# Another order of the same steps on four engines: tile 1 most of a layer behind tile 0, first-layer weight copies ahead of the bit rounding

**Trace summary.** The page is one execution under the profiler, slowest core; times in us unless marked ns, Lnnn a source line. Parts: engine busy times, 40 slices in busy tenths (PEclk is TensorE's granted clock), DMA queues, the critical chain, the costliest instruction groups (busy, mean ns, idle before and its releaser), DMA issues.

```text
span 184.6 us, 2190 instructions; the slowest of 8 cores (182.9 to 184.6 us)
## 1 busy us (share of the span) xinstructions
PE 141.2 (77%) x801; PEld 108.7 (59%) x801; DVE 91.1 (49%) x196; ACT 67.1 (36%) x139; POOL 64.1 (35%) x69
## 2 busy tenths in 40 slices
PE   0438999998799500999949868184949899999993
PEld 0437688855386300788727627054736778999881
DVE  0021116468462359605085386989692755642321
ACT  3151361546436696000740212065583461112210
POOL 4005540375482057201061134142574956201200
PEclk9999999999999965589996996969987999999999
DMA  5999999133331203300003030302337300000011
GB/s 174 295 275 342 346 321 335 46 114 119 115 92 35 90 0 99 101 0 0 0 0 99 0 99 4 99 9 91 99 114 181 99 10 0 4 0 0 0 57 57
DMA packets 6266, 18.09 MB, mean 98 GB/s; under 512 B 496, under 2 KB 752, under 8 KB 6128
## 3 DMA queue, kind: packets, MB, share of 16 engines
q1 hardware_dynamic: 5968, 15.69, 26.8%
q10 hardware_dynamic: 288, 2.27, 4.0%
HBM read 17.43 MB, written 0.52 MB: 97 GB/s over the span
## 4 chain that ended last, share of the span: by engine, by line
PE 67%; DVE 12%; ACT 9%; issue 4%; DMA 3%; POOL 3%; DVEq 0%; POOLq 0%; ACTq 0%
PE psum L168 12%; PE psum L169 12%; PE psum L170 11%; DMA ternary<-in_pack 3%; PE psum L966 3%; PE psum L940 3%; POOL w_low L359 2%; PE psum L916 2%; ACT w_high L399 2%; PE psum L912 2%; ACT bit_stage L442 2%; PE psum L931 2%; PE psum L1018 2%; PE psum L867 2%; PE psum L1124 2%
## 5 line engine op out<-in xcount | busy, mean ns | idle before, releaser
L359 POOL TENSOR_TENSOR w_low<-stage,w_high 128x512 fp32r<-128x512 f32 (+2 forms) x42 | 50.4, 1214 | 54.6 <-ACT w_high L399 54.5
L399 ACT ACTIVATE arena<-psum 128x512 f32<-128x512 f32 (+3 forms) x22 | 11.4, 518 | 36.4 <-PE psum L901 19.6
L399 ACT ACTIVATE w_high<-stage 128x512 fp32r<-128x512 f32 (+2 forms) x42 | 23.9, 590 | 0.0
L168 PE MATMUL psum<-w_high,h_split 128*128 128x448 f32 (+2 forms) x56 | 20.9, 374 | 0.6 <-DVE h_split L702 0.6
L169 PE MATMUL psum<-w_low,h_split 128*128 128x448 f32 (+2 forms) x56 | 20.3, 363 | 0.0
L170 PE MATMUL psum<-w_high,h_split 128*128 128x448 f32 (+2 forms) x56 | 20.3, 362 | 0.0
L168 PE MATMUL psum<-w_high,inner_split 128*128 128x512 f32 x30 | 13.1, 438 | 0.0
L169 PE MATMUL psum<-w_low,inner_split 128*128 128x512 f32 x30 | 12.7, 425 | 0.0
L170 PE MATMUL psum<-w_high,inner_split 128*128 128x512 f32 x30 | 12.5, 417 | 0.0
L168 PE MATMUL psum<-w_high,latent_split 128*128 128x512 f32 x4 | 2.5, 635 | 12.1 <-POOL w_low L359 9.5
L168 PEld LDWEIGHTS psum<-w_high,h_split 128*128 128x128 f32 x56 | 10.6, 188 | 2.1 <-issue 0.9
(11 more groups left out here) (203 smaller groups left out, 292.6 us busy)
## 6 DMA issues: line engine op xcount, KB each, us to landing
bit_stage<-in_bits SPq DMA_DIRECT2D x1, 2560.0 KB, 25.0
stage<-in_up SPq DMA_DIRECT2D x4, 512.0 KB, 15.9
stage<-in_down SPq DMA_DIRECT2D x4, 512.0 KB, 3.5
stage<-in_g SPq DMA_DIRECT2D x4, 448.0 KB, 3.2
stage<-in_u SPq DMA_DIRECT2D x4, 448.0 KB, 3.3
tables<-in_pack ACTq DMA_DIRECT2D x1, 1718.0 KB, 13.0
stage<-in_d SPq DMA_DIRECT2D x3, 512.0 KB, 3.8
tables<-in_pack SPq DMA_DIRECT2D x1, 566.0 KB, 27.2
```

Source lines behind the costliest of these rows:

```text
L168: pe.matmul(out, lhs[0], rhs[0], start=start, stop=False)
L359: g.tensor_tensor(low, src, f32(high), ALU.subtract).then_inc(w_low, 1)
L399: copy = lambda dst, src, **k: a.activation(dst, src, ACT.Copy, **k)
```

**Starting point.**

| | before |
|---|---|
| time, median of 3 runs | 188.58 us |
| profiled execution, its own time | 186.4 us |
| span of its slowest core | 184.6 us (the 8 cores: 182.9 to 184.6) |
| TensorE matmul busy | 141.2 us, 77% |
| VectorE busy | 91.1 us, 49% |
| ScalarE busy | 67.1 us, 36% |
| GpSimd busy | 64.1 us, 35% |
| mean granted TensorE clock, the 8 cores | 0.917 to 0.944 |

**Computes.**

```python
x = x + L0_attn(cond_mix(x, cond_128, L0_cond))            # 8 heads of 8, softmax over 32 keys, biases
x = x + L0_ffn(grouped_conv9(x, cond_128, fside_S_0))
x = x + L1_attn(cond_mix(x, cond_128, L1_cond))
x = x + L1_ffn(cond_mix(x, cond_128, L1_cond2))

cond_mix:  att = softmax(gelu(gelu(e @ W0 + b0) @ W1 + b1) @ W2 + b2)
           einsum('boi,bih->boh', einsum('bk,koi->boi', att, weight), x) + att @ bias_k
L0_ffn(h): top2 = sum of the two largest of h @ gate_w          # gate_w 512 x 8
           shared = relu(h @ up_w) ** 2 @ down_w                # 512 x 1024, 1024 x 512
           layernorm(shared + (h @ fc1_w @ expert_w * top2) @ fc2_w) * gamma + beta
L1_attn(h): h = layernorm(h) * g + b
           q, k, v = bitlinear(h, Wq), bitlinear(h, Wk), bitlinear(h, Wv)
           rope on q and k; 32 query heads of 16, 8 key heads; softmax over 32 keys
           bitlinear(result, Wo)
bitlinear(x, w): round(x * 127 / max|x|), round(w / mean|w|) clipped to -1..1, both scaled back
L1_ffn(h): 16 experts of 56, top 2 of softmax(h @ gate_w), silu(h @ g) * (h @ u), each expert's
           share of the result weighted, then @ d
```

**Patch.** The four lists are put in another order; no step, operand, size or wait condition changes. On ScalarE `weight.14` to `weight.17` now stand ahead of `ternary.0`. On TensorE `up.0:1` and `up.1:1` now come after `mix1:0`, and `turnx:0`, `qkv1:0`, `turnk:0`, `turnq:0` and `score1.0:0` around `down:1`; `kernels.2`, `latw.1` and several steps of the first attention move too. The PSUM banks follow from TensorE's list, so they change with it.

```diff
--- before.py
+++ after.py
@@ -81,42 +81,39 @@
 
 
 ORDER_TEXT = {
-    "sync": """z:0 z:1""",
+    "sync": """
+        z:0 z:1""",
     "gpsimd": """
-        pairs.1 pairs.2 weight.0 weight.1 weight.2 weight.3 weight.4 weight.5 weight.6 weight.7 weight.8 weight.9
-        latw.1 phase:0 weight.10 weight.11 hp:0 weight.12 weight.13 weight.14 weight.15 weight.16 weight.17
-        hp:1 norm0:0 norm1:0 weight.18 weight.19 weight.20 norm0:1 weight.21 weight.22 weight.23 norm1:1 weight.24
-        weight.25 weight.26 weight.27 weight.28 weight.29 weight.30 weight.31 weight.32 weight.33 weight.34
-        weight.35 weight.36 weight.37 weight.38 weight.39 weight.40 weight.41 silu.0:0 silu.1:0 silu.0:1
-        silu.1:1""",
+        pairs.1 weight.0 weight.1 weight.2 pairs.2 weight.3 weight.4 weight.5 weight.6 phase:0 latw.1 hp:0 weight.7
+        weight.8 weight.9 weight.10 weight.11 weight.12 weight.13 weight.14 weight.15 weight.16 weight.17 norm0:0
+        hp:1 norm1:0 weight.18 weight.19 weight.20 weight.21 weight.22 weight.23 weight.24 norm0:1 weight.25 norm1:1
+        weight.26 weight.27 weight.28 weight.29 weight.30 weight.31 weight.32 weight.33 weight.34 silu.0:0 weight.35
+        weight.36 weight.37 weight.38 silu.1:0 weight.39 weight.40 silu.0:1 weight.41 silu.1:1""",
     "scalar": """
-        kernels.0 weight.0 weight.1 y0:0 weight.2 y0:1 weight.3 latw.0 q0:0 latw.1 weight.4 soft0:0 q0:1
-        turnp0:0 wide0:0 weight.5 kernels.1 weight.6 sum0:0 kernels.2 weight.7 soft0:1 turnp0:1 wide0:1 weight.8
-        phase:0 sum0:1 weight.9 weight.10 hp:0 hs:0 phase:1 weight.11 weight.12 f:0 sq.0:0 weight.13 sq.1:0
-        gs.0:0 fs:0 hp:1 gs.1:0 hs:1 weight.14 ternary.0 weight.15 ternary.1 ternary.2 weight.16 ternary.3 weight.17
-        sq.0:1 f:1 sq.1:1 gs.0:1 fs:1 gs.1:1 weight.18 weight.19 weight.20 xqT:0 weight.21 v1:0 weight.22 qT1:0
-        weight.23 xqT:1 weight.24 soft1.0:0 weight.25 soft1.1:0 pT1.0:0 weight.26 v1:1 qT1:1 wide1:0 weight.27
-        pT1.1:0 sum1:0 weight.28 soft1.0:1 weight.29 pT1.0:1 soft1.1:1 weight.30 pT1.1:1 weight.31 weight.32
-        oqT:0 weight.33 wide1:1 sum1:1 weight.34 weight.35 zs:0 weight.36 weight.37 oqT:1 weight.38 choose:0
-        weight.39 silu.0:0 weight.40 weight.41 silu.1:0 zs:1 choose:1 silu.0:1 es.0:0 es.1:0
-        es.0:1 silu.1:1 es.1:1""",
+        kernels.0 y0:0 y0:1 weight.0 weight.1 latw.0 q0:0 weight.2 q0:1 soft0:0 kernels.1 wide0:0 turnp0:0 sum0:0
+        soft0:1 weight.3 weight.4 latw.1 phase:0 wide0:1 weight.5 weight.6 weight.7 weight.8 weight.9 hp:0 sum0:1
+        turnp0:1 hs:0 weight.10 weight.11 kernels.2 f:0 weight.12 weight.13 sq.0:0 phase:1 weight.14 weight.15 fs:0
+        weight.16 weight.17 sq.1:0 hp:1 gs.0:0 ternary.0 hs:1 gs.1:0 ternary.1 ternary.2 ternary.3 f:1 sq.0:1 sq.1:1
+        xqT:0 fs:1 weight.18 gs.0:1 weight.19 weight.20 gs.1:1 weight.21 weight.22 weight.23 weight.24 weight.25
+        qT1:0 weight.26 soft1.0:0 weight.27 v1:0 weight.28 pT1.0:0 xqT:1 weight.29 soft1.1:0 weight.30 pT1.1:0
+        wide1:0 weight.31 sum1:0 weight.32 weight.33 weight.34 v1:1 qT1:1 oqT:0 soft1.0:1 soft1.1:1 pT1.0:1 pT1.1:1
+        weight.35 wide1:1 zs:0 weight.36 sum1:1 weight.37 silu.0:0 oqT:1 choose:0 weight.38 weight.39 silu.1:0 zs:1
+        weight.40 choose:1 weight.41 silu.0:1 es.0:0 silu.1:1 es.1:0 es.0:1 es.1:1""",
     "vector": """
-        pairs.0 kernels.0 k0:0 latw.0 v0:0 vb0:0 latw.1 soft0:0 sum0:0 k0:1 v0:1 kernels.1 o0:0
-        vb0:1 soft0:1 x1:0 sum0:1 magnitude.0 kernels.2 magnitude.1 magnitude.2 o0:1 magnitude.3 x1:1 magnitude.4
-        hs:0 magnitude.5 magnitude.6 magnitude.7 gs0:0 magnitude.8 magnitude.9 scales fs:0 gs.0:0 gs.1:0 hs:1
-        clamp.0 clamp.1 clamp.2 clamp.3 norm0:0 gs0:1 norm1:0 fs:1 gs.0:1 gs.1:1 quant1:0 norm0:1 rope:0 km1:0
-        vb1:0 norm1:1 quant1:1 soft1.0:0 soft1.1:0 rope:1 sum1:0
-        km1:1 vb1:1 soft1.0:1 o1:0 soft1.1:1 quant2:0 sum1:1 x3:0 o1:1 zs:0 quant2:1 choose:0 silu.0:0
-        x3:1 zs:1 silu.1:0 choose:1 silu.0:1 es.0:0 es.1:0 silu.1:1 es.0:1 z:0 es.1:1 z:1""",
+        pairs.0 kernels.0 k0:0 latw.0 k0:1 soft0:0 v0:0 sum0:0 vb0:0 soft0:1 kernels.1 o0:0 x1:0 v0:1 sum0:1
+        magnitude.0 magnitude.1 vb0:1 magnitude.2 magnitude.3 latw.1 o0:1 hs:0 magnitude.4 kernels.2 magnitude.5
+        gs0:0 magnitude.6 x1:1 magnitude.7 magnitude.8 magnitude.9 fs:0 scales gs.0:0 hs:1 gs.1:0 clamp.0 clamp.1
+        norm0:0 clamp.2 gs0:1 norm1:0 quant1:0 clamp.3 fs:1 gs.0:1 gs.1:1 rope:0 km1:0 norm0:1 soft1.0:0 norm1:1
+        quant1:1 soft1.1:0 vb1:0 sum1:0 rope:1 o1:0 km1:1 quant2:0 soft1.0:1 soft1.1:1 x3:0 vb1:1 sum1:1 zs:0 o1:1
+        quant2:1 silu.0:0 choose:0 x3:1 zs:1 silu.1:0 choose:1 silu.0:1 es.0:0 es.1:0 silu.1:1 es.0:1 es.1:1 z:0 z:1""",
     "tensor": """
-        kernels.0 latw.0 mix0:0 mix0:1 qk0:0 vt0:0 latw.1 vrep0:0 score0:0 qk0:1 kernels.1 vt0:1 turnp0:0
-        kernels.2 sum0:0 val0:0 vrep0:1 score0:1 out0:0 turnp0:1 phase:0 sum0:1 val0:1 conv:0 out0:1 hturn:0
-        phase:1 latgate:0 up.0:0 up.1:0 bitsum conv:1 turnf:0 turns.0:0 turns.1:0 hturn:1 down:0 latgate:1
-        up.0:1 up.1:1 turnf:1 turns.0:1 mix1:0 turns.1:1 down:1 turnx:0 qkv1:0 mix1:1 vrep1:0 turnk:0 turnq:0
-        score1.0:0 score1.1:0 turnx:1 qkv1:1 turnp1.0:0 turnp1.1:0 vrep1:1 turnk:1 turnq:1 sum1:0 score1.0:1
-        val1:0 score1.1:1 turno:0 turnp1.0:1 turnp1.1:1 turno2:0 val1:1 out1:0 sum1:1 cmix:0 turno:1 gate1:0
-        g.0:0 turno2:1 u.0:0 out1:1 g.1:0 cmix:1 u.1:0 gate1:1 g.0:1 u.0:1 g.1:1 turng.0:0 turng.1:0 u.1:1
-        turng.0:1 down1:0 turng.1:1 down1:1""",
+        kernels.0 latw.0 mix0:0 mix0:1 qk0:0 vt0:0 qk0:1 score0:0 kernels.1 vrep0:0 turnp0:0 score0:1 val0:0 sum0:0
+        latw.1 out0:0 vt0:1 phase:0 turnp0:1 vrep0:1 conv:0 sum0:1 kernels.2 hturn:0 val0:1 out0:1 latgate:0 up.0:0
+        phase:1 turnf:0 up.1:0 conv:1 bitsum turns.0:0 turns.1:0 hturn:1 down:0 latgate:1 mix1:0 up.0:1 up.1:1
+        turns.0:1 turnx:0 turnf:1 turns.1:1 qkv1:0 down:1 turnk:0 turnq:0 score1.0:0 mix1:1 vrep1:0 turnp1.0:0
+        score1.1:0 turnx:1 qkv1:1 turnp1.1:0 val1:0 sum1:0 turnk:1 turno:0 turnq:1 vrep1:1 score1.0:1 score1.1:1
+        turno2:0 out1:0 turnp1.0:1 turnp1.1:1 cmix:0 val1:1 sum1:1 gate1:0 turno:1 g.0:0 turno2:1 u.0:0 out1:1 g.1:0
+        cmix:1 u.1:0 gate1:1 turng.0:0 g.0:1 turng.1:0 u.0:1 u.1:1 turng.0:1 g.1:1 down1:0 turng.1:1 down1:1""",
 }
 
 PARTS = {"up": 2, "sq": 2, "turns": 2, "gs": 2, "score1": 2, "soft1": 2, "turnp1": 2, "pT1": 2, "g": 2, "u": 2,
```

**Effect.** The kernel now needs 12.9% less time.

The changed kernel takes 164.11 us (median of 4 runs, 163.2 to 164.35) against 188.23 us for the kernel before in the same comparison: ratio 0.871, 95% interval 0.866 to 0.876.

What follows compares the result with a forecast made beforehand. TensorE was taken to bound the kernel whenever it has its operands, which it lacks at down:0 and in the norm, quantization and rotation chain. 8.5 + 2.5 + 3 - 2 = 12 us, from 188.6 to 176.5 us, range 171.5 to 183.5 us.

Steps and rivals of the forecast that it cites:

- The wait for the down weights: Start of down:0: TensorE's 9.48 us wait for GpSimd's low parts of the down weights shrinks to 1 us, 8.5 us saved.
- The chain of norms, quantization and rotation: From 92 to 145 us, TensorE idle for 16 us: tile 1's matmuls among tile 0's VectorE steps save 3 us.
- tile 1's lag: Tile 1's up and down matmuls put among tile 0's VectorE steps, from 92 to 145 us: 3 us saved.
- The losses elsewhere: A new wait of mix1:0 for tile 0's norm, and closer steps in the first attention: 2 us lost.
- The clock: Behind the long wait, 13 matmuls of down:0 take about 0.24 instead of 0.43 us each: 2.5 us saved.

**Why the prediction was right in direction and wrong in size.**

**The wait for the down weights: right.** It said that with weights 14 to 17 copied ahead of the bit rounding, TensorE's 9.5 us wait for GpSimd's low parts would go, and with it the low clock of the 13 matmuls behind it, together 11 us. With those four copies moved in the kernel before and nothing else, the wait was gone, the matmuls of down:0 were 0.23 us apart instead of 0.43, and the kernel took 175.0 us against 188.98 us: 14.0 us less, where 11 us were forecast. In the trace the start of down:0 moved 9.2 us and the stretch from down:0 to the end of down:1 became 3.0 us shorter. With the copies put back late in the changed kernel, a wait of 9.96 us and the slow matmuls returned, and it took 175.5 us.

The Trainium skill's page "TensorE: Matmul & The Clock Gate", section "Wait — 56ns, not 53.3ns?", has 426.7 ns from one matmul of 512 columns to the next at 1.2 GHz. The trace agrees: behind the long wait the matmuls were 0.43 us apart at a granted clock of 0.51, the lower of the two levels.

**The chain of norms, quantization and rotation: the wrong step.** The prediction counted 3 us for tile 1's lag there, because VectorE is busy for 37.4 of the 53 us from 92 to 145 us and the clamps would now fall among those steps. The lag brought 7.5 us (175.0 us with the early copies alone, 167.5 us with tile 1's lag added and the first attention as before). The prediction looked at VectorE only from 92 us on, mostly where it is busiest. In the stretch from down:0 to down:1, 30.6 us long, VectorE was busy for only 12.2 us; the change fills it to 19.9 of 26.9 us, with the clamps and all of tile 0's rotation. So the stretch behind it, from the end of down:1 to gate1:0, fell from 40.6 to 31.5 us, 9.1 us, of which the early copies alone had brought 1.0 us. TensorE's idle time in it fell from 13.4 to 9.7 us, and its busy time from 27.2 to 21.8 us, with fewer instructions left in it (160 to 144) and a clock of 0.95 instead of 0.87.

The start beneath down:1 pays only with the finer order behind it. The four runs below all have the early copies; three have the first attention in its old order, and one has it in the new order:

| | steps behind down:1 as before | steps behind down:1 as changed |
|---|---|---|
| tile 0 starts its second attention behind down:1 | 175.0 us | 171.6 us with the new first attention; about 175 us with the old one (estimate: 171.6 + 3.4) |
| tile 0 starts it beneath down:1 | 177.8 us | 167.5 us |

Started early alone, it was 2.8 us slower (about 1.5 us by the median core, and 0.9 us from down:0 to gate1:0 between two cores with a clock of 0.83 behind down:1): VectorE stood for 4.2 us at a mask of tile 0's values, with scores ready that its list had for later. With both, it was 7.5 us faster.

The column on the right hides one thing: the finer order alone does save time, but the late start with it ran at a low clock. From down:0 to gate1:0, on cores with a clock of 0.95 behind down:1 and 1.00 ahead of it, the early copies alone come to 64.0 us (26.26 + 37.75, of two cores), the finer order and new first attention with the late start to 60.6 us (26.0 + 34.6), and the changed kernel to 58.5 us (26.9 + 31.5). So at equal clock the finer order brings about 3.4 us and the early start on top of it about 2 us (estimates from single cores). On the slowest core of the late start the clock behind down:1 was 0.74, and the stretch 40.1 us instead of 34.6.

**The losses elsewhere: the wrong sign.** 2 us were taken off for a wait of mix1:0 and for a first attention whose steps stand closer together. The wait of mix1:0 is there (1.25 us), but it cost no clock: the granted clock of that stretch is 1.00. The first attention gained: put back in its old order, with all else as changed, the kernel took 167.5 us instead of 164.1. The new order takes away a 0.9 us wait of tile 1's sum and the wait of latgate:0 for its split activations, which was 0.6 us in the kernel before and 1.6 us in that run, where phase:1 no longer filled part of it. Down:0 starts 3.0 us earlier with the new first attention than with the early copies alone (61.5 and 64.5 us, medians of the eight cores).

**The clock: underrated.** The prediction counted it only behind the one long wait. Over the span, TensorE's busy time for the same 801 matmuls fell from 141.2 to 133.7 us, a third of the 22.4 us between the profiled spans, while the granted clock of the slowest core rose from 0.926 to 0.989; 2.5 us had been forecast, for the one wait.

The measured 24.1 us thus have two main causes and a smaller one. Step by step: four weight copies ahead of the rounding, 188.98 to 175.0 us; tile 0's second attention started under tile 1's down matmuls, with VectorE's list woven to suit, to 167.5 us; the first attention's order, to 164.1 us. These steps come from separate comparisons, in which the kernel before had medians of 188.2 to 189.0 us, and the medians are of two to four executions, so each is good to about 1 us.

Of the middle step most isn't the clock. Between cores with a clock of 0.95, from the end of down:1 to gate1:0, first the kernel with the early copies alone (core 2), then the changed one:

```profile
92.49:130.24 37.75, 24.31 (x157) 16.95 (x158) 30.83 (x61) 18.29 (x36) 17.42 (x17) 0.95 0.29 91
```

```profile
89.30:120.84 31.54, 21.82 (x144) 15.15 (x142) 26.90 (x51) 15.20 (x29) 13.02 (x13) 0.95 0.29 96
```

The stretch is 6.2 us shorter, and the one ahead of it 0.7 us longer (26.3 to 26.9 us, both at 1.00). That leaves 5.5 of the 7.5 us at equal clock. Two things stay open: the finer order behind down:1 wasn't tried with everything else as with the early copies alone, and the PSUM banks move with TensorE's list, so their share isn't known.

**What to carry to other kernels.**

When two tiles run one behind the other, list each engine's busy time in the stretch before the bottleneck as well as in it: VectorE was busy for 30.8 of 40.6 us in one and for 12.2 of 30.6 us in the other, and that is where the lag paid here. Move the start of the next phase and the orders of all engines behind it together, since each queue runs in its own order, and half of such an edit can bring nothing, or a loss (177.8 against 175.0 us). And look first for work with a late reader, like the roundings here, that stands in a queue ahead of work for which the bottleneck waits.

**What the runs showed of the hardware.**

- The same program ran 5.7 us apart on two cores of one chip (163.4 us at a mean granted clock of 0.979, 169.1 us at 0.939), in the run with the late start. From the end of down:1 to gate1:0 two of its cores had about the same idle time of TensorE (10.7 and 10.4 us), but one took 34.6 us at a clock of 0.95 and the other 40.1 us at 0.74. The time is that of the slowest core, so a low clock on a single core is paid in full.
- In the changed kernel all eight cores had a clock of 0.979 to 0.989 in the profiled run, and the spans lay within 2.8 us; before it was 0.917 to 0.944.
- VectorE's clamps took longer beside GpSimd's work. In the kernel before, the first of these rows is a clamp with GpSimd idle, the second the same form while GpSimd writes a low part (the third row):

```profile
71.70 0.29 DVE L647 TENSOR_SCALAR ternary<-ternary 128x512 bf16<-128x512 bf16 x1
...
72.37 1.40 DVE L647 TENSOR_SCALAR ternary<-ternary 128x512 bf16<-128x512 bf16 x1
```

```profile
72.35 1.26 POOL L359 TENSOR_TENSOR w_low<-stage,w_high 128x512 fp32r<-128x512 f32 x1 [0.97 <-ACT w_high L399]
```

  The eight clamp instructions took 9.5 us before and 5.6 us in the changed kernel, where GpSimd has written the low parts by then. That is nearly all of the fall of VectorE's busy time from 91.1 to 87.0 us with the same 196 instructions.
- A moved copy on ScalarE delayed a norm on VectorE by 4.6 us through GpSimd: ScalarE's copies of four weights stood behind it, GpSimd was idle for 5.2 us before their low parts, and the one-column power that the norm needed (0.55 us) stood behind those. The Trainium skill's page "PSUM — Partial Sum Buffer", section "Engine vs sequencer instructions", says that the queues of ScalarE, VectorE and GpSimd are strictly first in, first out; the trace agrees, since VectorE stood idle for 4.2 us ahead of vb1:0 in one run with tile 0's scores ready.
